# Experts with weights, gathers and bias rearranged, and a cross attention with split transposes and spread inverse sums

## The chip, the cores and the metric

The kernel runs on one core of one Trainium2 chip. The metric is the device time of one execution in microseconds, given as the median of three timed runs. One more execution was taken with the hardware profiler; all rows below are from it.

## The reference

Six residual blocks act on x, of shape 32 x 64 x 256 (2048 tokens of 256). The third and the fourth are the ones that the change touches; all numbers are float32.

```python
x = x + attention0(layernorm(x), ctx)
x = x + delta_net(layernorm(x), ...)
x = x + experts(layernorm(x), Wr, W1, b1, W2, b2)          # changed
x = x + cross_attention(layernorm(x), ctx, mask, bias, ...)  # changed
x = x + causal_attention(layernorm(x), Q, K, V, O)
x = x + quantised_ffn(layernorm(x), ...)

def experts(x, Wr, W1, b1, W2, b2):        # 8 experts, k = 512 tokens each
    scores = softmax(xt @ Wr)
    G, idx = top_k(scores.T, k)            # each expert chooses its tokens
    h = gelu(einsum('ekd,edh->ekh', xt[idx], W1) + b1[:, None, :])
    X_e = einsum('ekh,ehd->ekd', h, W2) + b2[:, None, :]
    return zeros.at[idx].add(G[..., None] * X_e)

def cross_attention(...):                  # 16 heads of 16, 64 queries, 256 keys
    scores = einsum('bhtd,bhsd->bhts', q, k) * scale + attn_mask
    scores = where(pad, -inf, scores)
    out = einsum('bhts,bhsd->bhtd', softmax(scores), v)
    return out @ Wo.T + bo
```

The keys and values of the cross attention are computed earlier, in the delta net stage, and lie in DRAM (kT_scr, v_scr).

## The kernel before, in words

The program is a row of stages, each with its own instruction streams for the five engines and a barrier of all engines and a clearing of semaphores at its end (class Scope, L61). x stays in SBUF as X, 16 tiles of 128 tokens. Order inside a stage is fixed by hand: each engine has one list of instructions, and semaphores tie them together.

**Layer norm** (stage_ln, L67) is a stage by itself: 16 bn_stats and 16 bn_aggr on DVE, a square root on ACT, a reciprocal on DVE. stage_feature_major (L1519) normalises each tile, transposes it on TensorE and keeps it in xnT.

**Route** (stage_moe_route, L1094) writes the normalised tokens to DRAM (xn_scr), computes the router's scores, finds the threshold of each expert in 15 rounds between DVE and TensorE, and then makes for each expert e the list of its 512 tokens and gates (idx_tab, gate_tab; L1346), two experts in flight. POOL and ACT are idle in its later part.

**Experts** (stage_moe_experts, L1371). SP first writes zeros to out_scr (16 transfers), then loads each expert's weights into one of two buffers, W1, W2, b1 and b2 in that order (L1405 to L1408), when the expert two before has been computed. POOL issues indirect DMAs: `gather(e + 1)` (four transfers of 128 rows from xn_scr, L1418), then, when DVE has made the expert's result, four scatters with addition into out_scr (L1432). TensorE: hidden(e) (8 blocks of 128 hidden columns, L1454, evicted with Gelu and b1 by ACT, L1491), turn(e + 1) (8 transposes of the gathered tokens, L1444, copied by DVE, L1502), rows(e) (four groups of 128 tokens, each 8 products, L1465, and one of a row of ones with b2, L1466). A float32 product of 8 appears as 16 records. y_made is raised once, after the fourth group; DVE then multiplies the four groups by the gates (L1512). At the end SP loads out_scr (2 MB) into SBUF and DVE adds it to X in one instruction (L1516). Then comes a layer norm stage (ln3) and a feature-major stage.

**Cross attention** (stage_cross_attention, L1563). A tile t is two batches; n = 2t + p counts batches, 32 in all. A batch has 8 pairs of heads (PAIRS), each a [128 x 256] block of scores. PSUM: banks 0 to 3 hold the 8 blocks of one n; banks 4 and 5 are shared by all other results in a list of jobs written ahead (L1602), each taking the bank after the one before; banks 6 and 7 hold the weighted values of even and odd tiles. For each n:

- TensorE: four transposes jobs of n (each two pairs, L1688), scores of n + 2 (L1679), then for even n the `row` job (output projection of tile t - 2, 4 products, L1713; transpose of the inverse sums of t - 1, L1718), for odd n the `scales` job (8 products with a selector that spread the inverse sums over rows, L1727) and the queries of t + 2 (L1668), then values of n (L1702). transposes(n, 2) waits for the copy of transposes(n, 0), as they share a bank; values(n) waits for all four copies.
- DVE: logits of n + 1 (scores plus the mask row, with the minimum, L1866), copies 1 and 3 of the transposes (L1873), and in between the queries' bias (L1856), the reciprocals (L1879), the weighting (L1887) and the update of X (L1895).
- ACT: exponentials of n + 1 (L1767), copies 0 and 2 (L1774), the copies of the inverse sums (L1780, L1786).
- POOL: for n the query blocks by parity of head (qm, L1820), the mask row (pad and amb, L1828, L1830) and for odd n bo added to X (L1835). scores(n) waits for qm, logits(n) for amb.
- SP: kT of n when scores(n - 2) are made, v of n when values(n - 2) are made, in this order for each n (L1633, L1641). The padding mask of all batches is loaded once ahead (L1628).

## Time and profile before

| | |
|---|---|
| timed runs, median (lowest, highest) | 2144.76 us (2140.13, 2147.29) |
| the profiled execution's own time | 2133.39 us |
| its span, from first to last instruction | 2131.6 us |
| mean granted TensorE clock | 0.816 of full speed |
| TensorE busy | 1534.0 us, 72% |
| DVE busy | 1054.0 us, 49% |
| ACT busy | 652.6 us, 31% |
| POOL busy | 369.3 us, 17% |
| route's last instructions | to 811.8 us |
| experts | 813.0 to 1131.5 us |
| ln3 and feature-major | 1132 to 1153.2 us |
| cross attention | 1153.9 to 1441.3 us |

Busy time is the sum of an engine's instructions, as a share of the span. It says how full an engine is on average over stages that have different limits. The last four lines are read off the timeline; a stage is over when all engines have met at its barrier.

### The profile page before, as it was taken

To read this page: it belongs to the slowest core of one execution; us is meant where nothing else is said; L and a number is where in the kernel's file an instruction comes from. 1 tells how busy PE (TensorE), PEld (TensorE's weight loads), DVE (VectorE), ACT (ScalarE), POOL (GpSimd) and SP (SyncE) were. 2 spreads that over 40 slices of the span, in tenths; PEclk is the share of its full clock that TensorE was granted. 3 is DMA by queue.
4 is the path that set the end of the run, shared out by engine and by line. 5 is a ranking of instruction groups with operands and counts; after the bars stand their busy time and mean duration, and the time that the engine had idled before them with its cause. 6 is when DMAs were issued, how large, how long until landed. Compare 5 with 4: busy or idle time off the path is not lost. (4 is left out here: it accounts for less than half of the span.)

```text
span 2131.6 us, 34823 instructions
## 1 busy us (share of the span) xinstructions
PE 1534.0 (72%) x13299; PEld 1065.5 (50%) x13303; DVE 1054.0 (49%) x2257; ACT 652.6 (31%) x1318; POOL 369.3 (17%) x490
## 2 busy tenths in 40 slices
PE   5669989898493325999973888884899897496018
PEld 3336757566272323656542666663577676343003
DVE  5458496683804472000004666643445457544971
ACT  2343434434020101121212666651222222224431
POOL 0117052250400001132320332310000000000600
PEclk9868697786675556999995899996999999698559
DMA  9312022122020004242312112213010010000001
GB/s 320 111 30 100 31 70 91 41 91 58 13 100 13 30 0 139 60 118 84 94 20 100 61 62 69 64 43 124 21 40 20 22 41 21 0 0 0 0 0 40
DMA packets 121644, 124.73 MB, mean 59 GB/s; under 512 B 41865, under 2 KB 102673, under 8 KB 120354
## 3 DMA queue, kind: packets, MB, share of 16 engines
q1 hardware_dynamic: 94946, 90.29, 13.9%
q10 hardware_dynamic: 20416, 24.12, 3.3%
q0 software_dynamic: 6144, 8.39, 2.2%
q8 instruction: 97, 1.59, 0.3%
q14 instruction: 41, 0.34, 0.0%
HBM read 82.92 MB, written 31.46 MB: 54 GB/s over the span
## 5 line engine op out<-in xcount | busy, mean ns | idle before, releaser
L1767 ACT ACTIVATE ca_prob<-ca_lg,ca_mn 128x256 f32<-128x256 f32 x256 | 127.9, 501 | 86.0 <-DVE ca_mn L1866 86.0
L2400 POOL TENSOR_SCALAR ff_u<-ff_u 128x2048 f32<-128x2048 f32 x6 | 34.5, 5748 | 586.1 <-ACT ff_u L2373 586.1
L1465 PE MATMUL ex_ps_y<-ex_w,ex_hT 128*128 128x256 f32 x512 | 120.1, 388 | 0.9 <-ACT ex_hT L1491 0.9
L1454 PE MATMUL ex_ps_h<-ex_xiT,ex_w 128*128 128x512 f32 x256 | 114.1, 604 | 8.1 <-DMA ex_b<-in_L_ffn_b_dram 8.1
L1866 DVE CUSTOM_DVE_ANT_0 ca_lg<-ca_ps,ca_amb 128x256 f32<-128x256 f32 x256 | 94.9, 419 | 37.2 <-PE ca_ps L1679 27.1
L1465 PEld LDWEIGHTS ex_ps_y<-ex_w,ex_hT 128*128 128x128 f32 x512 | 95.8, 192 | 21.9 <-issue 9.6
L1688 PE MATMUL ca_ps<-main_consts,ca_prob 128*128 128x128 f32 x512 | 72.2, 285 | 24.7 <-ACT ca_pT L1774 23.9
L1491 ACT ACTIVATE ex_hT<-ex_ps_h,ex_b 128x512 f32<-128x512 f32 x64 | 44.0, 687 | 145.7 <-PE ex_ps_h L1454 145.7
L2337 PE MATMUL ff_ps<-main_xnT,main_ffn_wT 128*128 x192 | 84.1, 601 | 6.1 <-DVE main_xnT L2437 6.1
L2004 PE MATMUL sa_ps<-sa_xu,sa_wq 128*128 128x256 f32 x256 | 64.6, 409 | 32.8 <-DMA sa_wo<-in_sa_OT_dram 14.6
L1432 POOL DMA_INDIRECT moe_out_scr<-ex_yg,moe_idx_tab x32 | 50.4, 1575 | 210.0 <-DVE ex_yg L1512 202.7
L2327 PE MATMUL ff_ps<-main_consts,ff_col 128*1 128x128 f32 x5 | 1.8, 352 | 115.1 <-DVE ff_col L2413 115.1
L1454 PEld LDWEIGHTS ex_ps_h<-ex_xiT,ex_w 128*128 128x128 f32 x256 | 48.8, 193 | 69.6 <-issue 69.6
L1512 DVE TENSOR_SCALAR ex_yg<-ex_ps_y,moe_gate_tab 128x256 f32<-128x256 f32 x32 | 13.3, 478 | 141.9 <-PE ex_ps_y L1466 141.9
L642 PE MATMUL dn_ps<-dn_wv,dn_ctxT 128*128 128x256 f32 x256 | 59.5, 386 | 27.1 <-DVE main_x L1031 27.1
L1418 POOL DMA_INDIRECT ex_xi<-moe_xn_scr,moe_idx_tab x32 | 31.1, 973 | 260.3 <-issue 260.3
L1688 PEld LDWEIGHTS ca_ps<-main_consts,ca_prob 128*128 128x128 f32 x512 | 56.1, 143 | 40.1 <-ACT ca_pT L1774 31.7
L1502 DVE COPY ex_xiT<-ex_ps_x 128x1024 f32<-128x1024 f32 x8 | 9.8, 1225 | 130.9 <-PE ex_ps_x L1444 130.9
L2004 PEld LDWEIGHTS sa_ps<-sa_xu,sa_wq 128*128 128x128 f32 x256 | 51.3, 206 | 43.8 <-issue 18.7
L1539 PE MATMUL fm_ps<-main_consts,fm_xn 128*128 128x128 f32 x96 | 28.5, 439 | 61.6 <-DVE fm_xn L1549 60.7
L642 PEld LDWEIGHTS dn_ps<-dn_wv,dn_ctxT 128*128 128x128 f32 x256 | 49.6, 194 | 41.5 <-issue 35.4
L632 PE MATMUL dn_ps<-dn_ctxT,dn_wk 128*128 128x512 f32 x128 | 66.7, 670 | 4.1 <-ACT dn_kT L744 4.1
(348 smaller groups left out, 3592.8 us busy)
## 6 DMA issues: line engine op xcount, KB each, us to landing
ex_w<-in_L_ffn_W_dram SPq DMA_DIRECT2D x16, 1024.0 KB
xa_ctxT<-in_ctxT_dram SPq DMA_DIRECT2D x32, 256.0 KB, 4.8
xa_ctxN<-in_ctx_dram SPq DMA_DIRECT2D x16, 512.0 KB, 6.1
kT_scr<-dn_kT ACTq DMA_DIRECT2D x16, 512.0 KB, 4.1
v_scr<-dn_v ACTq DMA_DIRECT2D x16, 512.0 KB, 4.8
ca_kT<-kT_scr SPq DMA_DIRECT2D x32, 256.0 KB, 2.9
ca_v<-v_scr SPq DMA_DIRECT2D x32, 256.0 KB, 2.6
sa_vs<-sa_v SPq DMA_DIRECT2D x16, 512.0 KB, 5.5
```

What stands on the lines that cost most here:

```text
L632: mm = nc.tensor.matmul(ps[:, 4 + f, :], wk[:, c, f * P:(f + 1) * P], ctxT[:, i % 2, c], start=(c == 0), stop=(c == DC - 1))
L642: mm = nc.tensor.matmul(ps[:, 6 + b, k * D:(k + 1) * D], ctxT[:, i % 2, c, b, k * P:(k + 1) * P], wv[:, c, :], start=(c == 0), stop=(c == ...
L1432: pool.indirect_dma_start(out_scr, bass.IndirectOffsetOnAxis(ap=idx_tab[:, e, c:c + 1], axis=0), yg[:, e % 2, c, :], None, compute_op=ALU. ...
L1454: mm = nc.tensor.matmul(ps_h[:, k % 4, :], w1[:, p, f, k * P:(k + 1) * P], xiT[:, p, f, :], start=(f == 0), stop=(f == DC - 1))
L1465: nc.tensor.matmul(out, hT[:, k, c * P:(c + 1) * P], w2[:, p, k, :], start=(k == 0), stop=False)
L1491: nc.scalar.activation(hT[:, k], ps_h[:, k % 4, :], ACT.Gelu, bias=b1[:, p, k:k + 1]).then_inc(m["h_ready"], 1)
L1688: mm = nc.tensor.transpose(ps[:, bank("pT", n, k), (j * 2 + c) * P:(j * 2 + c + 1) * P], prob[:, n % 2, 2 * k + j, c * P:(c + 1) * P], ident)
L1767: nc.scalar.activation(prob[:, n % 2, j], lg[:, n % 2, j], ACT.Exp, bias=mn[:, n % 2, j:j + 1], scale=-1.0, accum_out=sums[:, n // 2 % 2, ...
L1866: nc.vector.tensor_tensor_reduce(lg[:, n % 2, j], ps[:, j % 4, j // 4 * S2:(j // 4 + 1) * S2], amb[:, n % 2], 1.0, 3e38, ALU.add, ALU.min, ...
L2004: mm = nc.tensor.matmul(bank[:, 0:UT], w[:, c, f * P:(f + 1) * P], xu[:, p, c, :], start=(c == 0), stop=(c == DC - 1))
L2337: mm = nc.tensor.matmul(ps[:, n % 4, :], wT[:, c, n * P:(n + 1) * P], xnT[:, c, bass.ds(g * GT, GT)], start=(c == 0), stop=(c == DC - 1))
L2400: nc.gpsimd.tensor_scalar(u[:, k], u[:, k], -ROUND, None, ALU.add).then_inc(m["u_int"], 1)
```

## The change

**Route.** It gets buffers that outlive it: `early` holds w1, w2, b1, b2 and xi (two experts each), allocated in build_program. After its writes of normalised tokens SP writes X itself to out_scr and loads the weights of experts 0 and 1. POOL waits for the tokens to be in DRAM and for the lists of experts 0 and 1, then issues their eight gathers, and waits for them.

**Experts.** No zeros are written: out_scr already holds X, and the scatters add to it. The loops are written out. b2 is loaded on all 128 partitions, by a transfer of its own, after the results of the expert before. The product of ones with b2 is gone; instead DVE computes gb = gate x b2 (four instructions), and the eviction is ps_y x gate + gb. y_made is raised after two row groups and again after four; DVE evicts two groups each time, and POOL scatters two each time. At the end SP loads out_scr in four transfers straight into X, bn_stats follow each as it lands, and the aggregation, root and reciprocal stand in this stage; the ln3 stage is gone. ACT runs one square root ahead of time.

**Cross attention.** Banks: transposes in 4 and 5 only, the weighted values of a tile in 6, all else in 7. In each n TensorE makes transposes 0 and 1, then values(n - 1), then the side work (even n: scale products of t - 1, queries of t + 2; odd n: projection of t - 1, transpose of the inverse sums of t), then transposes 2 and 3, then scores(n + 2). pT has two buffers. The inverse sums are spread by POOL (rw, two instructions on 16 partitions, with a table `own`), and two products of 256 columns replace eight of 64. DVE multiplies the weighted values by the parity of the head and the scale (two instructions) and adds the two halves, 512 columns in one instruction, so the projection has two products instead of four. The mask row of n is loaded by its own small transfer, ahead of kT of n on SP; POOL makes qm and amb of n + 2 in loop n.

```diff
@@ stage_moe_route
+            sp.dma_start(out_scr.rearrange("(i p) d -> p i d", p=P), X[:]).then_inc(x_out, 16)
+            for e in range(2):
+                expert_weights(sp, a, early, e, w_in)
+                sp.dma_start(early["b2"][:, e], a["L0_ffn_b2"][e].partition_broadcast(P)).then_inc(w_in, 16)
...
+            for e in range(2):
+                pool.wait_ge(m["tab_used"], e + 3)
+                for c in range(SC):
+                    pool.indirect_dma_start(early["xi"][:, e, c, :], None, xn_scr.rearrange("i p d -> (i p) d"),
+                                            bass.IndirectOffsetOnAxis(ap=idx_tab[:, e, c:c + 1], axis=0)).then_inc(xi_in[e], 16)
...
+def expert_weights(sp, a, early, e, sem):
+
+    sp.dma_start(early["w1"][:, e % 2], a["L0_ffn_W1"][e].rearrange("(c p) h -> p c h", p=P)).then_inc(sem, 16)
+    sp.dma_start(early["w2"][:, e % 2], a["L0_ffn_W2"][e].rearrange("(c p) d -> p c d", p=P)).then_inc(sem, 16)
+    sp.dma_start(early["b1"][:, e % 2], a["ex_b1"][e]).then_inc(sem, 16)
...
@@ stage_moe_experts: POOL, TensorE, DVE
+                for j in range(2):
+                    pool.wait_ge(m["yg_ready"], e * 2 + j + 1)
+                    if e and j == 0:
+                        pool.wait_ge(m["scattered"], e * 64)
+                    for c in range(2 * j, 2 * j + 2):
+                        pool.indirect_dma_start(out_scr, bass.IndirectOffsetOnAxis(ap=idx_tab[:, e, c:c + 1], axis=0),
+                                                yg[:, e % 2, c, :], None, compute_op=ALU.add).then_inc(m["scattered"], 16)
...
-                    mm = nc.tensor.matmul(out, consts[0:1, C_ONES], b2[:, p, :], start=False, stop=True)
-                mm.then_inc(m["y_made"], 1)
...
+                    if c % 2:
+                        mm.then_inc(m["y_made"], 1)
...
+                for c in range(SC):
+                    nc.vector.tensor_scalar(gb[:, c], b2[:, e % 2], gate_tab[:, e, c:c + 1], None, ALU.mult).then_inc(m["gb_ready"], 1)
...
+                        ins = nc.vector.scalar_tensor_tensor(out=yg[:, e % 2, c], in0=ps_y[:, c // 2, (c % 2) * D:(c % 2 + 1) * D],
+                                                             scalar=gate_tab[:, e, c:c + 1], in1=gb[:, c], op0=ALU.mult, op1=ALU.add)
...
-            dve.wait_ge(m["moe_in"], 16)
-            nc.vector.tensor_tensor(X[:], X[:], moe[:], ALU.add)
+            for i in range(NT):
+                if i % CHUNK == 0:
+                    dve.wait_ge(moe_in[i // CHUNK], 16)
+                nc.vector.bn_stats(stats[:, i, :], X[:, i, :]).then_inc(m["stats_made"], 1)
...
@@ stage_cross_attention: SP
+                if t:
+                    sp.wait_ge(m["pad_ready"], n - 1)
+                sp.dma_start(pm[:, p], a["pad"][t, p].partition_broadcast(P)).then_inc(pm_in[p], 16)
...
@@ stage_cross_attention: TensorE
             for n in range(NP):
                 t, p = divmod(n, 2)
-                for k in range(4):
+                for k in range(2):
+                    transposes(n, k)
+                if n:
+                    values(n - 1)
+                if p == 0:
+                    if t:
+                        if t >= 2:
+                            pe.wait_ge(m["x_ready"], t - 1)
+                        pe.wait_ge(m["rT_ready"], t)
+                        scales(t - 1)
+                    if t + 2 < NT:
+                        queries(t + 2, SIDE)
+                else:
+                    pe.wait_ge(m["q_ready"], min(t + 3, NT))
+                    if t:
+                        pe.wait_ge(m["r_ready"], t)
+                        project(t - 1)
+                    turned(t)
+                for k in range(2, 4):
                     transposes(n, k)
                 if n + 2 < NP:
                     scores(n + 2)
...
@@ stage_cross_attention: ACT, POOL, DVE
+                act.wait_ge(m["q_made"], min(t + 4, NT))
...
+                for e in range(2):
+                    ins = nc.gpsimd.tensor_tensor(rw[:, e], rT[:, e * S:(e + 1) * S].unsqueeze(1).unsqueeze(1).to_broadcast([H, 2, DC, S]),
+                                                  own[:].unsqueeze(3).to_broadcast([H, 2, DC, S]), ALU.mult)
...
+                for e in range(2):
+                    ins = nc.vector.scalar_tensor_tensor(out=oe[:, e], in0=weighted[:, e], scalar=consts[:, C_PARITY, PAR + e:PAR + e + 1], in1=rb[:],
+                                                         op0=ALU.mult, op1=ALU.mult)
...
+                nc.vector.tensor_tensor(oT[:].rearrange("p f b s -> p b f s"), oe[:, 0].rearrange("p (b f) s -> p b f s", b=2),
+                                        oe[:, 1].rearrange("p (b f) s -> p b f s", b=2), ALU.add).then_inc(m["oT_ready"], 1)
...
```

## Rows read from the trace of the kernel before

**Rows 1.** Timeline, 792 to 834 us: start us, us, engine line op out<-in xcount [idle before <-releaser]
```profile
...
791.99 0.16 DVE L1354 SCALAR_TENSOR_TENSOR moe_idx_tab<-rt_part 128x4 f32 x1
...
813.03 0.27 DVE L1495 MEMSET ex_zero<- 128x256 f32 x1 [1.21 <-PEq L64]
...
823.92 1.97 PE L1444 MATMUL ex_ps_x<-main_consts,ex_xi 128*128 128x128 f32 x8 [12.57 <-DMA ex_xi<-moe_xn_scr,moe_idx_tab]
...
825.92 1.23 DVE L1502 COPY ex_xiT<-ex_ps_x 128x1024 f32<-128x1024 f32 x1 [12.62 <-PE ex_ps_x L1444]
...
834.02 16.14 PE L1454 MATMUL ex_ps_h<-ex_xiT,ex_w 128*128 128x512 f32 x32 [8.14 <-DMA ex_b<-in_L_ffn_b_dram]
...
```

**Rows 2.** Waits of TensorE, 834 to 1110 us: waited for, us in total, times, longest
```profile
...
PE ex_ps_x L1444 <- DMA ex_xi<-moe_xn_scr,moe_idx_tab: 14.2, 6, 2.9
...
```

**Rows 3.** Timeline, 854 to 883 us, TensorE, DVE and POOL in the experts
```profile
...
854.59 0.69 PE L1466 MATMUL ex_ps_y<-ex_b,main_consts 1*128 1x256 f32 x2
855.22 3.72 PE L1465 MATMUL ex_ps_y<-ex_w,ex_hT 128*128 128x256 f32 x16
...
868.15 1.66 DVE L1512 TENSOR_SCALAR ex_yg<-ex_ps_y,moe_gate_tab 128x256 f32<-128x256 f32 x4 [15.85 <-PE ex_ps_y L1466]
...
870.62 1.63 POOL L1432 DMA_INDIRECT moe_out_scr<-ex_yg,moe_idx_tab  x1 [45.08 <-DVE ex_yg L1512]
...
882.01 0.95 POOL L1418 DMA_INDIRECT ex_xi<-moe_xn_scr,moe_idx_tab  x1 [0.30 <-issue]
...
```

**Rows 4.** Timeline, 1115 to 1142 us, the end of the experts and what follows
```profile
...
1115.01 1.55 POOL L1432 DMA_INDIRECT moe_out_scr<-ex_yg,moe_idx_tab  x1 [0.30 <-issue]
...
1118.87 0.38 SPq L1410 DMA_DIRECT2D ex_moe<-moe_out_scr  x1
...
1127.04 4.42 DVE L1516 TENSOR_TENSOR main_x<-main_x,ex_moe 128x4096 f32<-128x4096 f32 x1 [17.87 <-DMA ex_moe<-moe_out_scr]
...
1132.59 5.32 DVE L83 BATCH_NORM_STATS2 ln_stats<-main_x  x16 [0.25 <-issue]
...
1140.98 0.79 DVE L1549 TENSOR_SCALAR fm_xn<-main_x,main_mean_rstd 128x256 f32 x2 [1.23 <-DVEq L1544]
...
```

**Rows 5.** Timeline, 1330 to 1441 us, inside the cross attention and its end
```profile
...
1330.77 1.15 PE L1679 MATMUL ca_ps<-ca_kT,ca_qm 32*128 32x256 f32 x16 [0.44 <-DMA ca_kT<-kT_scr]
...
1331.71 1.89 PE L1727 MATMUL ca_ps<-ca_rT,ca_sel 16*128 16x64 f32 x16
...
1333.53 1.16 PE L1668 MATMUL ca_ps<-main_xnT,ca_wq 128*128 128x128 f32 x8
...
1334.62 1.08 PE L1702 MATMUL ca_ps<-ca_pT,ca_v 128*32 128x128 f32 x32
...
1335.94 0.75 DVE L1887 TENSOR_TENSOR ca_oT<-ca_ps,ca_rb 128x256 f32<-128x256 f32 x2
1336.13 0.43 SPq L1633 DMA_DIRECT2D ca_kT<-kT_scr  x1
...
1337.41 1.09 PE L1688 MATMUL ca_ps<-main_consts,ca_prob 128*128 128x128 f32 x8 [0.68 <-ACT ca_pT L1774]
1337.44 0.41 DVE L1866 CUSTOM_DVE_ANT_0 ca_lg<-ca_ps,ca_amb 128x256 f32<-128x256 f32 x1
...
1338.81 0.69 DVE L1873 COPY ca_pT<-ca_ps 128x512 f32<-128x512 f32 x1
...
1340.22 1.99 PE L1713 MATMUL ca_ps<-ca_wo,ca_oT 128*128 128x256 f32 x8
...
1410.82 1.15 PE L1679 MATMUL ca_ps<-ca_kT,ca_qm 32*128 32x256 f32 x16 [0.48 <-DMA ca_kT<-kT_scr]
...
1440.90 0.42 DVE L1895 TENSOR_TENSOR main_x<-ca_ps,main_x 128x256 f32<-128x256 f32 x1 [4.01 <-PE ca_ps L1713]
...
```

**Rows 6.** Windows: length, busy us (count) by engine, granted clock, DMA share
```profile
...
1200.00:1230.00 30.00, 25.44 (x314) 21.16 (x314) 18.40 (x77) 20.28 (x72) 10.62 (x18) 1.00 0.17 55
...
```

**Rows 7.** DMA issues, 1200 to 1410 us: KB each, median us to landing
```profile
...
ca_kT<-kT_scr SPq DMA_DIRECT2D x26, 256.0 KB, 2.9
...
```

422 lines of the change are left out of this document (197 added, 225 removed).

## The prediction

> **What bounds the kernel now.** I read three views: the timeline around the two stages that change, the waits of TensorE in the experts, and the busy time by windows in the cross attention. The kernel is a row of stages with a barrier between them, so each stage adds its own length, and a gain in one is not swallowed by another.
>
> At the experts' start, the route stage is over and the first instruction of the new stage stands at 813.03; TensorE turns the first tokens at 823.92 and begins the first hidden product at 834.02, after the weights' last small load (its idle time names ex_b) [rows 1]. So 21 us pass with almost nothing computed. Inside the experts TensorE is dense: the wait that matters is for the gathered tokens, 14.2 us in 6 times, 2.9 at most [rows 2]. One expert was 8 k-blocks of hidden product, 8 transposes and four row groups. A row group is 16 products in 3.72 us, 0.07 of it under the next start (so 3.65), and a bias product that puts the next group off by 0.63 (854.59 to 855.22) [rows 3]. At the end DVE waits for the scattered result: scatter, load of 2 MB, an add of 4.42 us, a whole layer norm stage, and the feature-major stage begins at 1140.98 [rows 4].
>
> In cross attention one tile (two n) takes 16.0 us: the scores that are followed by the scale products stand at 1330.77 and, five tiles later, at 1410.82 [rows 5]. In 30 us TensorE is busy 25.44, DVE 18.40, ACT 20.28, POOL 10.62 [rows 6]. TensorE is the fullest, but its gaps are waits: 0.68 before the second pair of transposes, for ACT's copy of the first [rows 5]. So the time there is TensorE's work (13.6 of 16) plus a chain through the copies.
>
> **Experts: the start.** Weights, X's copy to the scratch and the gathers of two experts move into the route stage. Its rounds on DVE wait for no load, and the first expert's table stands at 792.1, 20 us before its end [rows 1], so eight gathers at 1.25 each (0.95, and 0.30 before it [rows 3]) fit behind it. Price zero; if the gathers came late, at most their own 10 us less that slack, which I bound by 3. Then transposes can start at 813.1: 1.97 to be done, DVE's copy from 825.92, 1.23, which makes 3.3 from the first to the hidden product: 816.4 instead of 834.02. Gain 17.6. The clock is low at either start (8 transposes in 1.97, 1.09 later [rows 1, 5]), so nothing changes there.
>
> **Experts: the steady part.** The bias product goes from 32 row groups: 32 x 0.63 = 20.2. It becomes gate x bias on DVE (four instructions) and one more operand in the eviction; DVE has 15.85 us idle ahead of its evictions [rows 3], so that costs nothing. Gathers stand on POOL behind the scatters of the expert before: scatters begin at 870.62, the last gather ends at 882.96 [rows 3], and TensorE has waited up to 2.9 by the time that it lands. Now two of the four scatters leave when half the row groups are done, seven us earlier, so the gathers stand behind two, 3.7 earlier (1.86 each [rows 4]), and these two start 0.6 earlier, after two evictions instead of four. 4.3 earlier is more than 2.9. The wait (14.2) goes, with 1.4 to spare, and with it the one slow group after it and the loop's branches, some 2. In all 36.5. Bounds: 28 if the gathers, which now run beside the next weights' load, land 1.5 later; 38.
>
> **Experts: the end.** The last eviction has two tiles (0.85 instead of 1.66) and POOL two scatters (1.86 apart) instead of four behind it: load issued at 1114.4 instead of 1118.87. Last chunk 8.2 after that, as 2 MB took before (1118.87 to 1127.04): 1122.6. Four bn_stats (5.32/16 each, 1.33), then as before 3.07 from the last bn_stats (1137.91) to the next stage's first (1140.98) [rows 4]. That is 1127.0, a gain of 14.0; the add, one barrier and 12 bn_stats are gone or lie under the load. Bounds 10 (chunks that land less evenly, by 3) and 15. Experts together: 68.1.
>
> **Cross attention: work.** By starts [rows 5]: a pair of transposes 1.09, scores 0.94, values 1.01, queries 1.09, scale products 1.82 (16 short ones), projection 1.83 (8), turning 0.2. The new scale products are 4 of the projection's size, the new projection 4 instead of 8: 0.95 each. Per tile TensorE has 4 x 1.09 + 2 x 0.94 + 2 x 1.01 + 1.09 + 0.95 + 0.95 + 0.2 = 11.5 instead of 13.2. DVE pays for it: the parity product is two instructions of the old oT form (0.75 for both) plus an add over 512 columns; 4096 took 4.42 [rows 4], so between 0.55 and 0.8; I take 0.70, and 0.1 for its wait. POOL's window gives 10.62/18 = 0.6 an instruction, so the spread of the inverses is 1.2 to 1.5 on an engine that idles two thirds.
>
> **Cross attention: the cycle.** I follow one tile; zero is DVE's first logits of an even n. Four logits take 1.37 (1337.44 to 1338.81), a kept copy 0.69 [rows 5].
> Even n. TensorE: two transposes to 0.7, values to 1.7, scales to 2.6, queries to 3.7, two transposes to 4.8. ACT copies the scales after the queries, to 4.3 (0.4 taken, half of a 512-column copy). DVE: four logits, copy, four logits = 3.4, waits to 4.35, queries' bias 0.55, parity and add 1.55, copy 0.65: 7.1.
> Odd n. The second transposes need DVE's copy, 7.1; values start at 7.7. Projection, turning, the other transposes are through at 11.1, where scores could follow.
> Here SP comes in. The values are now one n later, and SP issues v, then the mask row (new), then kT, in order, and v waits for the values. Before, kT went out 1.5 after the values' start (1334.62, 1336.13) and needed 2.9 to land [rows 5, 7]; scores were a whole n away (the 0.44 ahead of them that the row gives to kT ends as DVE's last logits do, so kT was at most just in time). Now it is 1.5 + 0.5 for the mask's issue + 2.9 = 4.9, and the scores stand in the same n: 7.7 + 4.9 + 0.1 = 12.7. Scores 1.15 and a signal 0.2: the next cycle begins at 14.05. (In the even half the same gate gives 0.7 + 5.0 + 1.35 = 7.05, level with DVE.)
> So a tile goes from 16.0 to 14.05, not to 12.55, which the engines alone would allow. 14 steady tiles x 1.95 = 27.3.
> Bounds: 12.55 (48 us gained), if kT lands in 1.5 less; 14.8, if the mask row's path is late (below).
>
> Edge: from the last scores (1410.82) to the last update's end (1440.90 + 0.42) were 30.5 us, since a tile's projection ran two tiles late in the program [rows 5]. Now it runs one late: from the same scores 1.35, then the even n without queries 5.65, the odd n's transposes, values, projection, turning and transposes to 9.6, last values 11.7, scales 12.6, ACT, parity and add 14.7, projection and update 16.3, plus 1.1 for a clock that has fallen: 18.8. Gain 11.7, bounds 8 and 13. The first tiles I leave at zero (3 either way): fewer mask bytes come first, but the third kT already waits for the values.
>
> **A rule weighed.** kT took 2.9 us for 256 KB [rows 7]. The Trainium skill ("DMA: Bandwidth & Descriptors", Anatomy of one DMA) has about 2.0 us fixed plus bytes over 436 GB/s, an estimate of 2.6 here; the trace is 0.3 above. Its Specifications say rows under 512 bytes are read, modified and written; the new mask row has 256 bytes a partition, which speaks against issuing it ahead of kT. By that page's formula the mask would add under 0.1 to kT's landing, and the sum would stand; no row prices the penalty.
>
> **The sum.** 17.6 + 36.5 + 14.0 + 27.3 + 11.7 = 107.1. The profiled execution took 2133.4 (span 2131.6), so 2026.3; the median of the timed runs, 2144.8, lies 11.4 above it, and I carry that over: 2038.
>
> **Rivals.**
> (A) kT is no gate. Its landing beats the scores, and the tile is 12.55: 14 x 1.5 = 21 less, 2017. For it: the landing of 2.9 is a median under the load of v beside it, and nothing else is on the queue. Against: the issue order puts two issues and that landing inside one n. Chance 0.17.
> (B) POOL's rows come late. The mask row must land before POOL builds the next bias row (two instructions), and the spread stands behind that. The mask goes out 1.5 after the values' start, the logits follow 6.35 after it, POOL's two instructions take up to 1.6: a landing of 3.2 still fits. At 3.9, 1.0 above kT's, each n is 0.75 longer: 14 x 2 x 0.75 = 21 more, 2059; the same price if the gathers keep half their wait (7) and the end gains 3 less. For: against kT's 2.9 that leaves 0.3. Chance 0.20. The Trainium skill ("SBUF — State Buffer", Who interferes with whom) adds that a DVE instruction with two SBUF inputs and a POOL one that reads SBUF exclude each other; no row here shows it, and by it the new add would wait up to one POOL instruction a tile, an estimate of under 14 us, the same side.
> (C) Slower: TensorE's clock falls to the lower level in the cross attention. Now that it waits for kT in each n, it is busy 11.5 of 14.05, 82%, against 25.44 of 30, 85% [rows 6], where the granted clock is 1.00. At half clock its work is 1.97/1.09 of 11.5, 20.8, and 1 us of waits remain: 21.8 a tile, 16 x 7.75 = 124 more, 2162. It decides from some 20.7 us a tile on (107 / 16 more than 14.05). Against: the waits are 1.6 at most at a time, and before there were such too. Chance 0.03.
> (D) The change does not do what it says: the gathers' wait stays whole and the tile stays at 16: 107.1 - 27.3 - 14.2 = 65.6, 2079. Chance 0.04.
>
> **Chances.** Forecast 0.56. The forecast's own range is 2028 to 2050; (A) and (B) take it to 2012 and 2064. Measurement tells 0.3%, 6.4 us, from no change. Faster 0.96, same 0.01, slower 0.03, the last from (C).
>
> **What would show it.** Hidden products start 3.3 after the route's barrier; row groups follow each other at 3.65; TensorE's wait for ex_xi is below 3 us in all. The feature-major stage starts about 20 after the last row group. In the cross attention TensorE waits for ca_kT before the scores of odd n for about 1.6, and scores of like n stand 14.05 apart: 12.6 is (A); a DVE wait for ca_amb is (B); a clock below 0.9 is (C). Wrong altogether would be an expert's period above 31 us or a tile above 15.

## The result: 2067.9 us, 3.6% faster, 4 us above the range

The changed kernel took 2067.87 us (median of four runs, 2063.04 to 2068.42) against 2145.40 (2140.13 to 2147.29) for the kernel before on the same chip: a ratio of 0.9637, 95% interval 0.9618 to 0.9656, or 77.5 us less. Forecast were 2038 and a range of 2012 to 2064. The profiled execution took 2068.42, its span was 2066.6, where the working had 2026.3: a miss of 42 us there, and of 30 at the median. The sign was right, the size was not.

The page's row of busy time (us, share of the span, instructions):

```profile
...
PE 1496.8 (72%) x12979; PEld 1038.9 (50%) x12983; DVE 1065.7 (52%) x2303; ACT 640.4 (31%) x1316; POOL 395.9 (19%) x522
...
```

TensorE's share is the same 72% as before: the average over the stages hides that one of them became denser and another thinner. The stages tell it.

**Experts.** Timeline of the changed kernel around the barrier between route and experts, which answers [rows 1]:

```profile
...
809.71 2.29 DVE L1351 TENSOR_TENSOR rt_hot<-rt_iota,rt_row 128x2048 bf16<-128x2048 f32 x1
810.37 2.45 POOL L1382 DMA_INDIRECT moe_xi<-moe_xn_scr,moe_idx_tab  x1 [0.30 <-issue]
...
813.13 0.95 POOL L1382 DMA_INDIRECT moe_xi<-moe_xn_scr,moe_idx_tab  x1 [0.30 <-issue]
...
814.58 0.16 DVE L1362 SCALAR_TENSOR_TENSOR moe_idx_tab<-rt_part 128x4 uint32<-128x4 f32 x1
...
818.90 1.94 PE L1460 MATMUL ex_ps_x<-main_consts,moe_xi 128*128 128x128 f32 x8 [4.64 <-PEq L64]
...
822.16 2.08 PE L1472 MATMUL ex_ps_h<-ex_xiT,moe_w 128*128 128x512 f32 x2 [1.31 <-DVE ex_xiT L1516]
...
```

From the end of the last table's instruction (814.74) to the first hidden product are 7.4 us instead of 22.2 (811.8 to 834.02): 14.8 gained. (The experiments below count from that instruction's start, which makes it 7.6.) The weights are no longer what is waited for. But the gathers end 3.6 us before the transposes, and six of the eight took 2.44 to 2.79 us each, beside DVE's comparison (L1351), where 0.95 was counted.

Timeline of TensorE and POOL in one expert, which answers [rows 3]:

```profile
...
868.54 14.05 PE L1483 MATMUL ex_ps_y<-moe_w,ex_hT 128*128 128x256 f32 x64
876.95 1.62 POOL L1446 DMA_INDIRECT moe_out_scr<-ex_yg,moe_idx_tab  x1 [13.31 <-DVE ex_yg L1534]
...
882.43 13.90 PE L1472 MATMUL ex_ps_h<-ex_xiT,moe_w 128*128 128x512 f32 x32
883.78 1.56 POOL L1446 DMA_INDIRECT moe_out_scr<-ex_yg,moe_idx_tab  x1 [3.33 <-DVE ex_yg L1534]
...
891.36 0.95 POOL L1435 DMA_INDIRECT moe_xi<-moe_xn_scr,moe_idx_tab  x1 [0.30 <-issue]
...
```

All waits of TensorE in the experts, 820 to 1054 us (waited for, total, times, longest), against [rows 2]:

```profile
...
PE ex_ps_h L1472 <- DVE ex_xiT L1516: 1.3, 1, 1.3
PE ex_ps_y L1483 <- ACT ex_hT L1504: 0.9, 1, 0.9
...
```

Four row groups stand in 13.89 us (868.54 to 882.43), 3.47 each, where one was 3.65 plus 0.63. The row for the gathered tokens, 14.2 us before, is gone.

Timeline of the end of the experts, against [rows 4]:

```profile
...
1054.56 0.88 DVE L1534 SCALAR_TENSOR_TENSOR ex_yg<-ex_ps_y,moe_gate_tab,ex_gb 128x256 f32<-128x256 f32 x2 [5.93 <-PE ex_ps_y L1483]
...
1061.38 2.03 SPq L1428 DMA_DIRECT2D main_x<-moe_out_scr  x4
1065.27 5.81 DVE L1543 BATCH_NORM_STATS2 ex_stats<-main_x 128x6 f32<-128x256 f32 x16 [9.83 <-DMA main_x<-moe_out_scr]
...
1074.31 0.41 DVE L1581 TENSOR_SCALAR fm_xn<-main_x,main_mean_rstd 128x256 f32 x1 [1.40 <-DVEq L1576]
...
```

19.75 us from the last eviction to the feature-major stage.

**Cross attention.** Timeline of one tile, from the scores of an even n over those of an odd n to the next, against [rows 5]:

```profile
...
1232.23 1.15 PE L1680 MATMUL ca_ps<-ca_kT,ca_qm 32*128 32x256 f32 x16 [1.29 <-issue]
...
1234.34 1.08 PE L1704 MATMUL ca_ps<-ca_pT,ca_v 128*32 128x128 f32 x32
...
1235.48 0.32 SPq L1660 DMA_DIRECT2D ca_v<-v_scr  x1
...
1235.84 0.43 SPq L1648 DMA_DIRECT2D ca_pm<-in_pad_dram  x1
...
1236.32 0.43 SPq L1651 DMA_DIRECT2D ca_kT<-kT_scr  x1
...
1239.38 0.85 POOL L1833 TENSOR_SCALAR ca_pad<-ca_pm 128x256 f32<-128x256 uint8 x1 [5.42 <-DMA ca_pm<-in_pad_dram]
1240.09 1.18 PE L1680 MATMUL ca_ps<-ca_kT,ca_qm 32*128 32x256 f32 x16 [2.27 <-issue]
...
1241.20 1.97 PE L1690 MATMUL ca_ps<-main_consts,ca_prob 128*128 128x128 f32 x8
...
1243.10 1.73 PE L1704 MATMUL ca_ps<-ca_pT,ca_v 128*32 128x128 f32 x32
...
1245.74 0.43 SPq L1651 DMA_DIRECT2D ca_kT<-kT_scr  x1
...
1249.21 1.15 PE L1680 MATMUL ca_ps<-ca_kT,ca_qm 32*128 32x256 f32 x16 [1.37 <-issue]
...
```

This tile takes 16.98 us, where 14.05 were forecast and 16.0 stood before. Read it from kT. It is issued 1.98 after the values begin (2.0 counted), and the scores begin 3.77 after that issue (3.0 counted). The 2.27 us ahead of the scores carry no name in the profile; that kT's landing ends them is shown by the first experiment. Behind that wait the transposes take 1.97 us instead of 1.09 and the values 1.73 instead of 1.08: the clock is at its lower level.

Windows of the changed kernel, against [rows 6], and its DMA issues from 1150 to 1300 us, against [rows 7]:

```profile
...
1210.00:1240.00 30.00, 21.41 (x227) 16.55 (x225) 17.70 (x69) 18.75 (x67) 9.30 (x16) 0.89 0.24 73
...
1270.00:1300.00 30.00, 23.62 (x250) 18.05 (x238) 17.45 (x74) 18.11 (x67) 10.49 (x18) 0.89 0.23 67
...
```

```profile
...
ca_kT<-kT_scr SPq DMA_DIRECT2D x18, 256.0 KB, 3.5
ca_pm<-in_pad_dram SPq DMA_DIRECT2D x18, 32.0 KB, 3.3
```

TensorE's granted clock was 1.00 in the window of before that the prediction read, and is 0.89 in both of these; the windows from 1120 to 1330 us have 0.86 to 0.94. kT lands in 3.5 us instead of 2.9, and the mask row of 32 KB itself lands in 3.3.

### The profile page after: what moved, and what is told of

Its sections match the earlier page's. It is cut to its first block and busy times, and to the rows that moved or that the text cites. A ratio compares the mean times of both kernels' runs of the same rounds, so it can differ in the third digit from the quotient of the medians.

```text
span 2066.6 us, 34023 instructions
## 1 busy us (share of the span) xinstructions
PE 1496.8 (72%) x12979; PEld 1038.9 (50%) x12983; DVE 1065.7 (52%) x2303; ACT 640.4 (31%) x1316; POOL 395.9 (19%) x522
## 3 DMA queue, kind: packets, MB, share of 16 engines
q1 hardware_dynamic: 100386, 91.28, 14.8%
## 5 line engine op out<-in xcount | busy, mean ns | idle before, releaser
L1472 PE MATMUL ex_ps_h<-ex_xiT,moe_w 128*128 128x512 f32 x256 | 114.2, 605 | 1.3 <-DVE ex_xiT L1516 1.3
L1483 PE MATMUL ex_ps_y<-moe_w,ex_hT 128*128 128x256 f32 x512 | 112.4, 380 | 0.9 <-ACT ex_hT L1504 0.9
L1483 PEld LDWEIGHTS ex_ps_y<-moe_w,ex_hT 128*128 128x128 f32 x512 | 96.6, 190 | 15.8 <-issue 2.9
L1504 ACT ACTIVATE ex_hT<-ex_ps_h,moe_b 128x512 f32<-128x512 f32 x64 | 44.0, 687 | 176.2 <-PE ex_ps_h L1472 176.2
L1680 PE MATMUL ca_ps<-ca_kT,ca_qm 32*128 32x256 f32 x512 | 47.1, 490 | 63.4 <-issue 57.7
L1472 PEld LDWEIGHTS ex_ps_h<-ex_xiT,moe_w 128*128 128x128 f32 x256 | 49.7, 194 | 61.3 <-issue 59.2
L1690 PEld LDWEIGHTS ca_ps<-main_consts,ca_prob 128*128 128x128 f32 x512 | 66.9, 161 | 24.4 <-issue 13.7
L399 DVE TENSOR_TENSOR dn_Ti<-dn_Ti,dn_prod 128x150 f32<-128x150 f32 (+15 forms) x144 | 66.4, 461 | 4.9
L2031 PE MATMUL sa_ps<-sa_xu,sa_wk 128*128 128x256 f32 x256 | 62.9, 385 | 8.0 <-ACT sa_k L2112 7.1
L396 DVE TENSOR_TENSOR dn_prod<-dn_Lg,dn_Ti 128x150 f32<-128x150 f32 (+15 forms) x144 | 64.8, 450 | 4.9
```

Source lines behind the costliest of these rows:

```text
L396: step.done(eng.tensor_tensor(made, Lg[:, slot, j, j + 1:].unsqueeze(1).to_broadcast(shape), Ti[:, slot, c0:last, j:j + 1].to_broadcast(sh ...
L399: step.done(eng.tensor_tensor(rest, rest, made, ALU.subtract))
L1472: mm = nc.tensor.matmul(ps_h[:, k % 4, :], w1[:, p, f, k * P:(k + 1) * P], xiT[:, p, f, :], start=(f == 0), stop=(f == DC - 1))
L1483: mm = nc.tensor.matmul(ps_y[:, c // 2, (c % 2) * D:(c % 2 + 1) * D], hT[:, k, c * P:(c + 1) * P], w2[:, p, k, :], start=(k == 0), stop=(k ...
L1690: mm = nc.tensor.transpose(ps[:, 4 + k % 2, (j * 2 + c) * P:(j * 2 + c + 1) * P], prob[:, n % 2, 2 * k + j, c * P:(c + 1) * P], ident)
L2031: mm = nc.tensor.matmul(bank[:, 0:UT], w[:, c, f * P:(f + 1) * P], xu[:, p, c, :], start=(c == 0), stop=(c == DC - 1))
```

## The experiments

All ratios are to the kernel before, run beside. Differences in us from the changed kernel's 2067.87 are between sets of runs; the kernel before had medians of 2140.57 to 2146.61 in them. The length of a tile is the time from the first to the last scores (of 32 n, so 31 steps or 15.5 tiles) over 15.5: 268.1 us and 17.3 a tile in the changed kernel, 246.2 and 15.9 in the kernel before.

**kT early.** SP issues kT of n + 1 before v of n, so that it no longer stands behind the wait for the values.

```diff
+            def keys(n):
+                t, p = divmod(n, 2)
+                if t:
+                    sp.wait_ge(m["s_made"], n - 1)
+                sp.dma_start(kT[:, p], kT_scr[t, p]).then_inc(kT_in[p], 16)
+
+            keys(0)
             for n in range(NP):
...
-                if t:
-                    sp.wait_ge(m["s_made"], n - 1)
-                sp.dma_start(kT[:, p], kT_scr[t, p]).then_inc(kT_in[p], 16)
+                if n + 1 < NP:
+                    keys(n + 1)
```

> The changed kernel with one edit on SP in the cross attention: kT of n + 1 is issued ahead of v of n, so it no longer stands behind the wait for the values; v and the mask row stay in their order, so the mask row of n + 1 still goes out behind v of n, after the values. Theory K (kT's landing gates the scores, 3.5 to 3.8 us after an issue that stands behind the values and the mask row, and the clock that TensorE loses in that wait makes the rest longer): the tile goes from 16.98 us to 12.6 to 13.5, the granted clock returns to 1.00, and the time falls by 14 x 3.5 to 4.4, 49 to 61 us, to 2007 to 2019. Theory M (POOL's rows, made behind the mask row's landing, are the gate, and kT only stands beside it): the mask row still lands some 3.5 after its issue and its logits row is ready 5.1 after it, so a tile stays above 16 and the time within 10 of 2068. In between (about 14 to 15 a tile, 25 to 40 less), the mask row becomes the next gate as soon as kT is gone.

2048.27 us, ratio 0.9547 [0.9509, 0.9584]; a tile 15.6 us. Its waits, 1140 to 1340 us:

```profile
...
DVE ca_lg L1894 <- POOL ca_amb L1843: 29.7, 12, 3.4
...
PE ca_ps L1728 <- POOL ca_rw L1855: 25.0, 12, 3.0
...
```

The time fell by 20 us, and none of the three ranges was met: theory K had 49 to 61, the case in between 25 to 40, theory M at most 10. TensorE's waits ahead of the scores are gone from this window, so kT was a gate, worth 1.7 a tile; behind it stands the next, the mask row through POOL, and the granted clock is still 0.83 to 0.89 in the windows from 1120 to 1330 us. That is the row which rival (B) named, only one gate later than it was put.

**Mask once.** The rows of all batches come in one transfer ahead of the loop, as before the change.

```diff
...
+            sp.dma_start(pm[:], a["pad"].rearrange("i b s -> (i b) s").partition_broadcast(P)).then_inc(pm_in[0], 16)
             for n in range(NP):
                 t, p = divmod(n, 2)
-                if t:
-                    sp.wait_ge(m["pad_ready"], n - 1)
-                sp.dma_start(pm[:, p], a["pad"][t, p].partition_broadcast(P)).then_inc(pm_in[p], 16)
...
```

> The changed kernel, but the mask of all batches is loaded once ahead of the cross attention's loop, as in the kernel before; kT stays behind v. Theory K: kT goes out 0.5 earlier after the values and without a transfer of short rows ahead of it, so if that transfer is what took kT's landing from 2.9 to 3.5, each n is 1.0 to 1.1 shorter, and the waits of TensorE end below the length at which its clock falls: 14 x 2 to 14 x 3.5 us, 28 to 50 less, 2018 to 2040. Theory M: POOL's rows are free too, so the same or more; what tells them apart is whether TensorE still waits ahead of the scores (K) or not (M). If the mask transfer costs nothing but its issue: 0.5 an n, 14 less.

2015.69 us, ratio 0.9393 [0.9366, 0.9419]; a tile 13.97 us; the granted clock is 1.00 in five of the six windows from 1120 to 1300 us and 0.94 in the other. Its DMA issues:

```profile
...
ca_kT<-kT_scr SPq DMA_DIRECT2D x21, 256.0 KB, 3.0
```

One small transfer less per n, and 52 us go, 2 more than theory K had at most; TensorE still waits ahead of the scores, as it says. The forecast's cycle, less the 0.5 of the mask's issue, would be 13.55; 0.4 remain, and part of TensorE's waits has POOL's query blocks as their end (26.4 us in 18 times over the stage). What exactly the 0.4 are was not separated.

**Both.** The two diffs above together.

> The mask rows of all batches come in one transfer ahead of the stage, and kT of n + 1 is issued ahead of v of n. With the mask rows away the tile was 13.97 us, and TensorE still waited 0.98 to 1.50 us before the scores. Theory 1: that remainder is kT, gated by v as in the forecast (kT goes out only after the values have started). Then with both edits the tile is the engines' own, 12.55 to 13.0: 14 tiles times 1.0 to 1.4 us off 2015.7, so 1996 to 2002. Theory 2: the remainder is something else (exponentials, POOL's query blocks, the copies of the transposes): then nothing more goes, 2012 to 2018, and another name stands at the wait before the scores.

1994.9 us, ratio 0.9323 [0.9299, 0.9347]. The scores' line in this kernel (count, ns min/median/max, first to last start), and its window:

```profile
...
L1684 PE MATMUL ca_ps<-ca_kT,ca_qm x512: 373/374/790, 1094.7 to 1289.2; 32*128 32x256 f32 x171
...
```

```profile
...
1170.00:1200.00 30.00, 28.14 (x358) 21.07 (x357) 24.78 (x102) 25.26 (x91) 14.17 (x24) 1.00 0.29 85
...
```

194.5 us over 15.5 tiles are 12.55: the cycle that the prediction had worked out for the engines alone. Theory 1 holds. TensorE is busy 94% of the window. Among its waits from 1140 us to the last scores the largest is 0.5 us long.

**Both early, the mask still in small transfers.** The call of keys(n + 1) stands ahead of the loop's v again, and keys holds the mask row's transfer too (shown against the kernel with kT early, whose loop loses the lines of the mask row):

```diff
             def keys(n):
                 t, p = divmod(n, 2)
+                if t:
+                    sp.wait_ge(m["pad_ready"], n - 1)
+                sp.dma_start(pm[:, p], a["pad"][t, p].partition_broadcast(P)).then_inc(pm_in[p], 16)
                 if t:
                     sp.wait_ge(m["s_made"], n - 1)
```

> The mask row and kT of n + 1 both go out ahead of v of n; the mask is still loaded by 32 small transfers. kT alone early gave 2048.3 (the mask row became the next wait), mask loaded once gave 2015.7, both edits 1994.9. Theory 1: the small transfer costs only by its place behind the values: with the row early too the tile is about 12.5 and the kernel 1995 to 2000. Theory 2: the small transfer costs by itself, 0.5 to 0.6 us on the landing of the kT behind it (3.4 to 3.5 instead of 3.0), whatever its place: but kT then has a whole n of slack, so this too gives under 2003, and only the landing time of kT in the trace tells it: 3.4 by theory 2, 3.0 by theory 1.

1993.17 us, ratio 0.9306 [0.9291, 0.9322]; a tile 12.51. Its DMA issues:

```profile
...
ca_kT<-kT_scr SPq DMA_DIRECT2D x21, 256.0 KB, 3.5
ca_pm<-in_pad_dram SPq DMA_DIRECT2D x21, 32.0 KB, 3.3
```

Both theories agree on the time, and the landing decides: 3.5, as theory 2 has it. The small transfer makes the kT behind it land 0.5 to 0.6 later at both places where it was tried, but what cost the time was its place: behind the values, with scores waiting in the same n.

**Warm.** The changed kernel with the last transposes of each n made three times over. This adds 8 products of 128 columns per n, 16 a tile, and removes nothing.

```diff
-                for j in range(2):
-                    for c in range(2):
+                for j, c in [(j, c) for _ in range(3 if k == 3 else 1) for j in range(2) for c in range(2)]:
+                    if True:
```

> The changed kernel, but the fourth job of transposes of each n is made three times over, with the same result: 1.1 us more of TensorE's work in each n, just where it waits for kT. If the fallen clock is a part of the tile's 16.98 us (transposes in 1.97 instead of 1.09 and values in 1.73 instead of 1.08 behind the long wait): the clock stays at 1.00, the tile becomes 1.2 to 1.6 shorter although TensorE does more, and the time falls by 17 to 22, to 2046 to 2051. If the low clock costs nothing, since TensorE would wait anyway: the same time or up to 10 more.

2044.08 us, ratio 0.9515 [0.9487, 0.9544]; a tile 15.8. A window of it:

```profile
...
1180.00:1210.00 30.00, 26.16 (x319) 20.83 (x318) 20.96 (x86) 20.54 (x75) 12.81 (x22) 1.00 0.26 75
...
```

More work and 24 us less. The added products lie in time that was waited anyway, and the granted clock is 1.00 in five of the seven windows from 1120 to 1330 us and 0.94 in two, where the changed kernel had 0.86 to 0.94. So the lower clock had cost about 1.5 us a tile; about, because the changed kernel's own tile varies (17.3, and 17.0 in the second execution below).

**Experts alone and cross attention alone.** Each takes one half of the change and leaves the other as before: in the first the function stage_cross_attention and its selector table are those of before, in the second they alone are the changed ones.

> The changed route and experts stages with the cross attention of before. Read from the profiled executions, the experts' three parts gave 14.8 + 41.2 + 13.7 = 69.7 us, against 68.1 predicted. Theory 1: the stages add up one by one, so this runs at 2146.6 - 69.7 = 2077. Theory 2: the median of before holds some 11 us that its profiled execution lacks, and they lie in the experts part: then it is faster, about 2066, and the changed cross attention is worth nothing or costs.

> The kernel before with the changed cross attention alone. Theory 1: the 11 us by which the profiled execution of before lay under its median lie in the old cross attention, and the experts gave 69.7; then the change of the cross attention is worth 78.7 - 69.7 = 9 us, 2138. Theory 2: the profiled executions tell it rightly, the stage is 7.4 us longer than before (288.3 to 295.7): 2154. The forecast for this part alone was 27.3 + 11.7 = 39.0 less, 2108; no theory left standing expects that.

2071.08 us, ratio 0.9668 [0.9642, 0.9695], so 71 us (65 to 77) from the experts; 2128.0 us, 0.9929 [0.9906, 0.9953], so 15 us (10 to 20) from the cross attention. Theory 1 had 69.7 and 9; the second part gave a little more. The parts sum to 86, the whole gave 78, just within the intervals' widths. So the experts gave about what was forecast (68.1) and the cross attention less than half of its 39.0: the whole miss stands there.

**The kernel before and the changed kernel again**, profiled once more each (the kernel before twice).

> The kernel before, unchanged, profiled again. Theory 1: the 11.4 us between its profiled execution and its median are falls of TensorE's clock in the cross attention, which that one execution was spared (granted clock 1.00 in all windows read); with the same cross attention another profile had 0.87 to 1.00 and took 255.4 us instead of 246.2 from the first to the last scores. Then a second execution shows windows under 1.00 there, about 255 us and a span near 2142. Theory 2: the 11.4 us lie in other stages: then 246 us again, clock 1.00, and the span changes elsewhere.

> The kernel before once more, for the spread of the cross attention between executions. Theory 1: 246 to 258 us from the first to the last scores, and the span follows it one by one. Theory 2: that stretch is the same in each, and the span varies with the other stages.

> The changed kernel, unchanged, profiled again. Its first profile had 268.1 us from the first to the last scores with a granted clock of 0.83 to 0.94; kernels with the same cross attention had 258 to 265. Theory 1: the clock's part varies by execution: 258 to 268 here. Theory 2: 268 is its fixed length and the others were helped by their own edits: 267 to 269.

Spans 2145.6, 2141.3 and 2065.6. The scores' line of the kernel before in the first of these, and a window of it:

```profile
...
L1679 PE MATMUL ca_ps<-ca_kT,ca_qm x512: 374/374/791, 1166.3 to 1420.5; 32*128 32x256 f32 x171
...
```

```profile
...
1240.00:1270.00 30.00, 23.96 (x270) 18.87 (x262) 18.60 (x79) 19.08 (x66) 10.61 (x18) 0.94 0.22 72
...
```

254.2 us from the first to the last scores, 254.4 in the other, against 246.2 in the execution that the prediction was read from; in that one most windows of this stage had a clock of 1.00, in these many have 0.89 to 0.96. So 8 of the 10 and 14 us between the executions lie in this stage, and its granted clock is what the windows show to differ; the rest is spread. Theory 1 holds for most of it. The changed kernel had 268.1 and 263.7: it varies too. Two things follow. The old cross attention was granted less than full clock although none of TensorE's waits from 1180 to 1300 us was longer than 1.6 us, so a wait of 2.3 us is not needed for it; what decides was not separated. And against these two executions the new stage is 9 to 14 us longer from the first to the last scores, not 21.9.

**The bias product back.** A product of a row of ones with a row of 256 columns stands behind each of the 32 row groups again.

```diff
-                                              start=(k == 0), stop=(k == HC - 1))
+                                              start=(k == 0), stop=False)
+                    mm = nc.tensor.matmul(ps_y[:, c // 2, (c % 2) * D:(c % 2 + 1) * D], consts[0:1, C_ONES], consts[0:1, 0:2].rearrange("p a b -> p (a b)"), start=False, stop=True)
```

The row that it adds is a constant one, so the output is not the reference's.

> The changed kernel with a product of one row of ones and a constant row of 256 columns put back behind each of the 32 row groups; the output gets a constant row added, all else is as in the changed kernel. Theory 1: a bias product costs what the row groups have lost, 4.28 - 3.47 = 0.81 us each: 32 times 0.81 = 26 us more, 2094. Theory 2: it costs its distance between starts in the trace of before, 0.63 each: 20 us more, 2088, and the remaining 6 us came from elsewhere (products that run closer). Theory 3: less than 10 us, if the row groups got shorter for another reason, as the gathers' traffic.

2088.34 us, ratio 0.9739 [0.9709, 0.977], 20.5 above the changed kernel's 2067.87. Timeline:

```profile
...
872.21 3.69 PE L1483 MATMUL ex_ps_y<-moe_w,ex_hT 128*128 128x256 f32 x16
875.83 0.69 PE L1485 MATMUL ex_ps_y<-main_consts 1*128 1x256 f32 x2
876.46 3.72 PE L1483 MATMUL ex_ps_y<-moe_w,ex_hT 128*128 128x256 f32 x16
...
889.28 11.00 PE L1472 MATMUL ex_ps_h<-ex_xiT,moe_w 128*128 128x512 f32 x25
...
```

The four groups span 17.07 us (872.21 to 889.28) against 13.89 without: 0.80 for each bias product. Of this 0.63 is its own distance between starts, and the group ahead of it takes 3.62 to 3.65 instead of 3.47. From the first hidden product to the last eviction the experts are 25 us longer, as theory 1 had it; at the median only 20 show. In the profiled execution the cross attention took 258.4 us and not 268.1, and the stages behind it 6.8 more; that the median meets theory 2's 2088 is a balance of such differences.

**Late scatters.** POOL waits for all four row groups before an expert's first scatter.

```diff
-                    pool.wait_ge(m["yg_ready"], e * 2 + j + 1)
+                    pool.wait_ge(m["yg_ready"], e * 2 + 2)
```

> The changed kernel, but POOL issues the first two scatters of an expert only when all four row groups are evicted, as before the change; so the gathers of the next expert stand behind four late scatters again. Theory 1 (as predicted): TensorE's wait for the gathered tokens comes back, 14.2 us in six times in the trace of before, less a bit as TensorE's period is now 2.6 to 3.2 us shorter, so more: a gather that before was 2.9 late is now 2.4 (6 x 4) + ... at most 5 late: 14 to 30 us, 2082 to 2097. Theory 2: the wait went because the rest of the stage's traffic (weights early, no zeros) let the gathers land faster: then under 5 us.

2078.94 us, ratio 0.9696 [0.9677, 0.9715]. Waits of TensorE in the experts:

```profile
...
PE ex_ps_x L1460 <- DMA moe_xi<-moe_xn_scr,moe_idx_tab: 9.8, 6, 1.7
...
```

The wait is back, so theory 1 has the right cause, and its size is 9.8, below my 14: with the rest of the change as it is, the same order of scatters makes the gathers 1.7 late at most, not 2.9. The experts grew by 8.8 us from the first hidden product to the last eviction, and the way to the feature-major stage by 4.2 for the two scatters more: 13.0 together, against 11 to 13 at the medians and ratios.

**Gathers behind the tables.** POOL waits for the tables of all experts before the eight gathers.

```diff
-                pool.wait_ge(m["tab_used"], e + 3)
+                pool.wait_ge(m["tab_used"], E + 2)
```

> In the route stage POOL issues the eight gathers only when the tables of all experts are made. In the changed kernel six of them took 2.44 to 2.79 us each while DVE worked on the tables, the last two 0.95. Theory 1: DVE's work slows them: now all eight take 0.95, the last ends 10 us after the tables, and hidden products start 12 to 13 us after them instead of 7.6: 5 us more, 2073. Theory 2: the gathers into this buffer are slow of themselves (first use, other traffic): 2.5 each, 22 us after the tables, 2085.

2070.77 us, ratio 0.9669 [0.9653, 0.9685]. The line of the gathers (ns min/median/max, first to last start), and below it the same line of the changed kernel:

```profile
...
L1382 POOL DMA_INDIRECT moe_xi<-moe_xn_scr,moe_idx_tab x8: 942/946/1180, 812.2 to 821.2; - x8
...
DMA to landing us min/median/max: 2.7/2.8/3.2
```

```profile
...
L1382 POOL DMA_INDIRECT moe_xi<-moe_xn_scr,moe_idx_tab x8: 944/2466/2791, 796.0 to 814.4; - x8
...
DMA to landing us min/median/max: 2.7/4.3/4.9
```

Theory 1: it is DVE's work that slows a gather, from 0.95 to 2.5 us, and its landing from 2.8 to 4.3. The trace of the changed kernel narrows it down. In the rows around the barrier above, the comparison ends at 812.00 and the gather beside it at 812.82; five of the six slow gathers end 0.82 to 0.84 us after the end of a comparison, the sixth 1.06. So each looks as if it did its work only once the comparison was over. The gather at 813.13 took 0.95 while TensorE still ran its products of the tables and DVE stood idle, and the DMA engines had moved nothing from 760 to 796 us, so neither TensorE nor the early loads are the cause. The hidden products start 17.9 us after the tables and not 12 to 13: most of the difference is the 3.6 from the last gather's end to the transposes, which the prediction left out too. The start is 10 us longer, but the median only 2.9: the cross attention of this profiled execution took 259.1 us, not 268.1.

**Expert 1's gathers in the experts stage.** Only expert 0's four gathers stay in the route.

```diff
-            for e in range(2):
+            for e in range(1):
                 pool.wait_ge(m["tab_used"], e + 3)
...
+            for c in range(SC):
+                pool.indirect_dma_start(xi[:, 1, c, :], None, xn_scr.rearrange("i p d -> (i p) d"),
+                                        bass.IndirectOffsetOnAxis(ap=idx_tab[:, 1, c:c + 1], axis=0)).then_inc(x1_in, 16)
...
```

> The changed kernel, but only expert 0's tokens are gathered in the route stage; expert 1's four gathers are the first instructions of POOL in the experts stage. Theory: gathers beside the route's last DVE instructions take 2.5 us instead of 0.95, because the two exclude each other, so that eight of them end 3 after the last table, and the stage waits for them. Then four end before it, the stage begins 4.1 sooner, and expert 1's tokens, needed some 17 us later, are there: 3 to 4.5 us less, 2064. Rival: the stage's end waits for something else (the weights, X's copy): no change.

2057.38 us, ratio 0.9575 [0.9539, 0.961]. The first hidden product comes 4.3 us after the tables instead of 7.6, so 3.3 are this edit's. The other 7 or so are not: the cross attention, whose code is the same, took 258.6 us in this profile. All four timed runs (2048.64 to 2059.31) lie under all four of the changed kernel (2063.04 to 2068.42), so this is more than the spread of one kernel's runs; why an edit two stages earlier shortens the cross attention is not shown.

**Put together.** The mask once, kT early and this edit; then both early (small transfers) and this edit.

> The changed kernel with the mask rows of all batches in one transfer, kT of n + 1 issued ahead of v of n, and the gathers of expert 1 moved from the route into the experts stage. The first two together gave 1994.9; the last shortened the way from the tables to the hidden products from 7.6 to 4.3 us. They lie in stages apart, so 1994.9 - 3.3 = 1991.6. If the gathers of expert 1 came late in the experts stage, or its wait were what TensorE is short of, 1995 or more.

> Mask row and kT of n + 1 ahead of v of n, mask in 32 small transfers, and the gathers of expert 1 moved into the experts stage. The first two edits gave 1993.2, the third shortens the way to the hidden products from 7.6 to 4.3 us: 1990 if the parts add up; with the mask in one transfer the same step gave 1.5 us (1994.9 and 1993.4 in two sets of runs).

1993.44 us, ratio 0.9307 [0.9291, 0.9322], and 1993.15 us, 0.9283 [0.9255, 0.9311]. With 1993.17 for both early alone these can't be told apart; the 3.3 us of the gathers are inside the spread. All are about 7% under the kernel before and 3.5% under the changed one.

## Why the prediction was wrong, step by step

Forecast and profiled executions, in us gained (all else: stages that the change doesn't touch, and the first tiles):

| step | forecast | measured |
|---|---|---|
| experts, start | 17.6 | 14.8 |
| experts, steady | 36.5 | 41.1 |
| experts, end | 14.0 | 13.7 |
| cross attention, first to last scores | 27.3 | -21.9 |
| edge, last scores to last update | 11.7 | 12.9 |
| all else | 0 | 4.4 |
| sum | 107.1 | 65.0 |

- **Start, 2.8 too much.** The weights were hidden, as said. "Price zero" for the gathers was wrong: 0.95 a gather was taken from rows where DVE was idle beside them; here it was not. And transposes "at 813.1" forgot that the last gather has to land before the barrier. The bound of 3 held.
- **Steady part, 4.6 too little.** The gathers' wait is gone because of the early scatters: with late ones it is back. The bias product was mis-sized: by its distance between starts 0.63, by taking it away and putting it back 0.80; over 32 that is 5.4 us.
- **End, right**, and for the reason given: late scatters alone lengthen it by 4.2 of the 13.7.
- **The cycle is the step that failed.** Its frame was right: TensorE waits ahead of the scores for a kT that goes out behind the values, and with kT and the mask row out of the way a tile is the 12.55 that was worked out (the second digit is luck, as DVE's steps in it were mis-sized, see below). Two numbers in it were not. First, "needed 2.9 to land": that was a landing with nothing but v beside it; behind the mask row it is 3.5. Twice a tile that is 1.2. The mask row was given a price for its issue (0.5) and for POOL's path, and none for the kT right behind it. Second, the clock. Rival (C) argued that waits of 1.6 had been borne before, and took full clock from one window with 1.00. But the same execution has 0.95 from 1180 to 1210 us and 0.94 from 1300 to 1330, and two further executions of the kernel before have 0.89 to 0.96 in most windows of this stage. In the changed kernel the wait became 2.3 in the tile shown, and the transposes and the values behind it ran at the lower level: 0.9 and 0.65 longer. That is 1.5 a tile, as in the warm run. With a rest of 0.5 that stayed unexplained this makes the 3.2 a tile between 14.05 and 17.3: 49 us.
- **A reading of before.** The prediction had kT's scores "a whole n away". They were not: kT went out at 1336.13, 1.5 us after the start of the values, and the next scores are these, 3.02 us later, where an n takes 8:

```profile
...
1339.15 1.15 PE L1679 MATMUL ca_ps<-ca_kT,ca_qm 32*128 32x256 f32 x16 [0.65 <-DMA ca_kT<-kT_scr]
...
```

From 1190 to 1411 us the scores follow kT's issue by 2.91 to 3.64 us, and the end of DVE's last logits by 0.15 to 0.88. So kT had next to no slack in the kernel before either. The prediction's "at most just in time" held.

- **The rivals.** None came out as written. (A) was two edits away, and then its tile was exact. (B)'s mechanism is the second gate: at 3.3 the mask row lands just in time while kT is late, and decides once kT is early. (C) was thought of as all or nothing, a clock that stays down for the whole stage; the trace has a granted clock of 0.89, some falls in each tile, and a price near 25 us instead of 124. A middle between forecast and (C) was not in the range. (D) gave 2079 by a tile that stays at 16; the tile got longer, and the gathers' wait did go.
- **The carry-over.** The 11.4 us between the profiled execution of before and its median lie mostly, by some 8 us, in the old cross attention, where that execution was granted more of the full clock. They belong to before alone: the two profiled executions of the changed kernel ran at its median. Adding them to the forecast as a constant had no ground, since the tile of 14.05 was an absolute length, worked out at full clock: without them the forecast would have been near 2026, and the miss 42 us. That the error lay on the side of the result is luck.
- **All else, 4.4.** The stages behind the last update, whose code is the same, took 690.3 us in this execution of before and 684.3 in the changed kernel; the route ends 2.9 later. Why is not shown.
- **A small one.** The add of DVE joins halves of 256 columns, not 512 as the texts ahead say, and takes 0.43 us; the two products by parity take 0.87. Together 1.30, where 1.45 were counted: too small to matter while kT is the gate.

The rule that was weighed falls in this place. By "Anatomy of one DMA" of the Trainium skill's page "DMA: Bandwidth & Descriptors" the mask row would land in an estimated 2.1 us and kT in 2.6. That fit is stated for transfers that POOL issues, and the prediction used it for SP's; the trace has 3.3 and 3.5, and the measurement decides. The same page's Specifications (rows under 512 bytes are read, modified and written) point the way that the trace went, since this row has 256 bytes a partition. But no run here varied the row's size, so that this is the cause is argued, not shown.

For rival (B) the Trainium skill ("SBUF — State Buffer", Who interferes with whom) has the rule that a DVE instruction with two SBUF inputs and a POOL one that reads SBUF exclude each other. The new add has two such inputs, and all 16 of them took 0.43 to 0.50 us, with POOL's mask row instruction beside some of them at its usual 0.85: nothing of that size is seen there. It is seen in the route: DVE's comparison has two SBUF inputs, and the gathers beside it take 2.5 us instead of 0.95 and end after it. The page infers that this kind of DVE instruction leaves POOL's issue of transfers alone; in this trace it does not.

## What to carry to other kernels

When a change shortens the distance between a load's issue and its use, price the load with everything that the change puts ahead of it on its queue, and its landing from a trace where that neighbour is there too; the small row cost more than its bytes: taking it out of the loop was worth 52 us, and taking both it and kT out of the values' way 73 to 75. Read a stage's clock from all its windows, and from more than one execution, not from one window. Before granting full clock to a stage that gets new waits, work out the case in which the clock falls for a part of each period, not only for good, and see whether an execution of the kernel before already shows it. And before carrying the gap between a profile and its median over to a forecast, profile once more, and see which stage the gap lies in.

## What the runs showed of the hardware

- TensorE's clock fell within one tile: behind a wait of 2.27 us and the scores the same transposes took 1.97 us and not 1.09. With the mask loaded once, waits of up to 1.8 us left the granted clock at 1.00 in five of six windows; in two executions of the kernel before, with waits of up to 1.6 us, most windows had 0.89 to 0.96.
- Adding 16 products a tile to a stage in which TensorE waited for a load made the whole kernel 24 us faster (2067.87 to 2044.08).
- A transfer of 32 KB to 128 partitions landed in 3.3 us, and made a 256 KB transfer right behind it land in 3.4 to 3.5 instead of 2.9 to 3.0, at both places in the order that were tried.
- Indirect gathers issued while DVE compared 128 x 2048 elements took 2.5 us on POOL instead of 0.95, ended 0.82 to 1.06 us after that comparison, and landed in 4.3 instead of 2.8. A DVE copy out of PSUM beside a gather (1.22 us, from 816.99, in the run with expert 1's gathers moved) left it at 0.95.
- A product with one row of weights costs 0.80 us where its own distance between starts is 0.63: the group ahead of it gets longer too.
